# A fused transformer layer: stores of keys and values on GpSimd's queue, and another order of the first batch

### Which function is being tuned?

```python
x = x + attention_with_rotary_and_bias(layernorm(x), layernorm(ctx), gate)   # layer 0
x = x + tanh(layernorm(x) @ W1 @ W2 @ W3 + bias)
x = x + attention(layernorm(x), ctx, ctx, mask)                             # layer 1
x = x + mixture_of_8_experts_top2(layernorm(x))
# x is (4, 256, 128), ctx is (4, 1601, 128), float32; 16 heads of 8, 1601 keys
```

### Which lines change?

The stores of keys and values, 52 transfers in all, move from SyncE's program to GpSimd's, each chunk's behind the split of that chunk. The token loads of chunks 2 and 3 of the first batch move there too. The first sample is written in banks 0 to 3, ahead of the first scores, and made before the reciprocal deviations of chunks 2 and 3 are spread; these now go to banks 4 and 5, behind the first two units. Some side work of the first batch moves by up to three slots, and in later batches VectorE's and GpSimd's split of the queries comes later. The shift of the first batch is loaded ahead of the last part of chunk 1, and the loads of the second batch are in another order.

```diff
--- before.py
+++ after.py
@@ slots of the first batch @@
-        first = {0: (0, 2), 6: (0, 3), 23: (1, 0), 27: (1, 1), 40: (1, 2), 46: (1, 3)}
+        first = {2: (0, 2), 8: (0, 3), 23: (1, 0), 27: (1, 1), 40: (1, 2), 46: (1, 3)}
-SPREAD_X_AT = ((0, 11), (0, 14))
-QUERIES_AT = ((0, 13), (0, 16))
+SPREAD_X_AT = ((0, 14), (0, 17))
+QUERIES_AT = ((0, 15), (0, 18))
 TURN_RSTD_AT = {(0, 22): 1, (1, 6): 2, (2, 6): 3}
-CENTRE_X_AT = ((0, 18), (0, 20))
+CENTRE_X_AT = ((0, 19), (0, 21))
@@ TensorE @@
-                for bank in (LOW, HIGH):
-                    fill(bank, "sample", j, c)
+                if j == 0:
+                    pe.wait_ge(qa_scaled, 3)
+                else:
+                    for bank in (LOW, HIGH):
+                        fill(bank, "sample", j, c)
-                    for half, bank in enumerate((LOW, HIGH)):
+                    for half, bank in enumerate((2 * c, 2 * c + 1) if j == 0 else (LOW, HIGH)):
...
+                            last.then_inc(first_made if j == 0 else made[bank], 1)
...
-            for k in range(KEY_STEPS[1]):
+            for k in range(2):
                 keys(0, 1, k)
-            pe.wait_ge(rs_ready, 3)
-            pe.wait_ge(qa_scaled, 3)
-            for n in (2, 3):
-                spread_rstd(n, n).then_inc(r_spread, 1)
             for c in range(2):
                 sample(0, c)
             turn_maxima(0)
+            keys(0, 1, 2)
             for u in range(2):
-
-                pe.wait_ge(cn_ready, 3 + u)
                 scores(u)
+
+            pe.wait_ge(rs_ready, 3)
+            for n in (2, 3):
+                pe.wait_ge(cn_ready, n - 1)
+                spread_rstd(n + 2, n).then_inc(r_spread, 1)
+            pe.wait_ge(cn_ready, 4)
@@ SyncE @@
-            def store_keys(b, n):
-                c, s = NC * b + n, n % 2
-                (t0, t1), (k_0, k_1) = CHUNKS[n], CHUNK_KEYS[n]
-                sp.dma_start(G["k_dram"][0, b, :, :, k_0:k_1], kp0[:, s, :, 0:k_1 - k_0]).then_inc(k0_out[s], 16)
-                bank, _ = last_values(n)
-                sp.wait_ge(seen[bank], side.of(bank, "v", b, n))
-                sp.dma_start(G["v_dram"][1, b, :, t0:t1], v1s[:, s, 0:t1 - t0]).then_inc(v1_out[s], 16)
-                sp.wait_ge(lo1, c + 1)
-                sp.dma_start(G["k_dram"][1, b, :, :, k_0:k_1], kp1[:, s, :, 0:k_1 - k_0]).then_inc(k1_out[s], 16)
-                if n == NC - 1:
-                    sp.dma_start(G["v_dram"][0, b], v[:, b % 2]).then_inc(v0_out, 16)
...
-            load_tokens(0)
+            for n in range(2):
+                load_tokens(n)
             sp.dma_start(xtok[:, 0:2, :], G["x_tok"][:, 0:2, :]).then_inc(xtok_in, 16)
             load_turned_chunk(0, 0)
             sp.dma_start(x[:, 0:SQ], G["x_t"][:, 0:SQ]).then_inc(x_in, 16)
             load_tables(0)
-            load_tokens(1)
             load_turned_chunk(0, 1)
             load_tables(1)
             load_bias(0)
-            load_tokens(2)
-            load_tokens(3)
-            load_turned_chunk(0, 2)
-            load_turned_chunk(0, 3)
+            for n in (2, 3):
+                load_turned_chunk(0, n)
             sp.wait_ge(gaps_set, 2)
             place_keys(0, 0)
-            place_keys(0, 1)
-            load_shift(0)
             load_bias(1)
             load_tables(2)
+            place_keys(0, 1, (0, 1))
+            load_shift(0)
+            place_keys(0, 1, (2,))
             sp.dma_start(xtok[:, 2:XT, :], G["x_tok"][:, 2:XT, :]).then_inc(xtok_rest_in, 16)
             sp.dma_start(x[:, SQ:NT], G["x_t"][:, SQ:NT]).then_inc(xrest_in, 16)
             load_bias(2)
-            store_keys(0, 0)
-            store_keys(0, 1)
             load_token_rows(1)
             sp.dma_start(G["pick"][:], G["pick_in"]).then_inc(pick_in, 16)
             place_keys(0, 2)
             store_rstd(1)
+            load_rstd_tiles(1)
             place_keys(0, 3)
-            load_rstd_tiles(1)
+            load_rstd(1)
             load_turned(1)
-            load_rstd(1)
             load_token_rows(2)
-            store_keys(0, 2)
-            store_keys(0, 3)
             load_queries_of(1)
...
@@ GpSimd @@
+            def store_keys(b, n):
+                c, s = NC * b + n, n % 2
+                (t0, t1), (k_0, k_1) = CHUNKS[n], CHUNK_KEYS[n]
+                pool.wait_ge(lo0, c + 1)
+                pool.dma_start(G["k_dram"][0, b, :, :, k_0:k_1], kp0[:, s, :, 0:k_1 - k_0]).then_inc(k0_out[s], 16)
+                bank, _ = last_values(n)
+                pool.wait_ge(seen[bank], side.of(bank, "v", b, n))
+                pool.dma_start(G["v_dram"][1, b, :, t0:t1], v1s[:, s, 0:t1 - t0]).then_inc(v1_out[s], 16)
+                pool.wait_ge(lo1, c + 1)
+                pool.dma_start(G["k_dram"][1, b, :, :, k_0:k_1], kp1[:, s, :, 0:k_1 - k_0]).then_inc(k1_out[s], 16)
+                if n == NC - 1:
+                    pool.dma_start(G["v_dram"][0, b], v[:, b % 2]).then_inc(v0_out, 16)
...
             power_of(*CHUNKS[0])
             x_power(0, 0, 2)
             ones_of_keys(0, 0, H8 // 2)
+            for n in (2, 3):
+                load_tokens(n)
             power_of(*CHUNKS[1])
             pool.memset(v[:, 0].rearrange("p t h c -> p (t h c)"), 1.0).then_inc(values_set, 1)
             pool.memset(v1s[:].rearrange("p s t h c -> p (s t h c)"), 1.0).then_inc(values_set, 1)
             parts(0, 0)
+            store_keys(0, 0)
             pool.memset(zeros[:], 0.0).then_inc(zeroed, 1)
+            parts(0, 1)
+            store_keys(0, 1)
             power_of(CHUNKS[2][0], KT)
-            parts(0, 1)
             ones_of_keys(1, 0, H8)
             pool.memset(v[:, 1].rearrange("p t h c -> p (t h c)"), 1.0).then_inc(values_set, 1)
             parts(0, 2)
+            store_keys(0, 2)
             x_power(1, 2, XT)
             power_of_rows(1)
             parts(0, 3)
+            store_keys(0, 3)
             for b in range(1, NB):
                 for n in range(NC):
                     norm_context(b, n)
@@ -908,13 +917,16 @@
                     look_at_mask(0)
                 for n in range(NC):
                     parts(b, n)
+                    store_keys(b, n)
+                    if b == NB - 1 and n == 1:
+                        query_parts(0)
...
-                    query_parts(b - 2)
+            query_parts(1)
@@ VectorE @@
-                bank = (4, 5, 2, 3)[n]
+                bank = 4 + n % 2
...
             rest_of_queries(0)
+            norm_context(1)
             both_values(0, 0, 0)
-            norm_context(1)
             low_queries(0)
+            rotate_keys(0, 1)
+            for c in range(2):
+                sample_maxima(0, c)
+            make_shift(0)
             token_stats(2)
             token_stats(3)
             deviations(CHUNKS[2][0], KT)
-            rotate_keys(0, 1)
             for k in range(2):
                 both_values(0, 1, k)
             for n in (2, 3):
                 norm_context(n)
-            for c in range(2):
-                sample_maxima(0, c)
-            make_shift(0)
             keys(0, 2)
...
+                keys(j + 1, 0)
+                keys(j + 1, 1)
                 if j > 1:
                     query_parts(j - 2)
-                keys(j + 1, 0)
-                keys(j + 1, 1)
```

More of the change, by code:

```diff
@@ L251, in main_path @@
             "gate_exp", "gate_step", "expert_sum"))
+        first_made, first_seen = sem("first_sample"), sem("first_maxima")
         least_ready, lowest_ready = sem("least_ready"), sem("lowest_ready")
@@ L379, in sample @@
                         if h == H8 - 1:
-                            last.then_inc(made[bank], 1)
+                            last.then_inc(first_made if j == 0 else made[bank], 1)
             def turn_maxima(j):
-                for bank in (LOW, HIGH):
-                    pe.wait_ge(seen[bank], side.of(bank, "sample", j, 1))
+                if j == 0:
+                    pe.wait_ge(first_seen, 4)
+                else:
+                    for bank in (LOW, HIGH):
+                        pe.wait_ge(seen[bank], side.of(bank, "sample", j, 1))
                 fill(LOW, "maxima", j)
@@ L628, in load_tokens @@
                 t0, t1 = CHUNKS[n]
[L629 to L633, removed]
+                sp.dma_start(tok[0:TS, t0:t1, :], G["ctx"][0, TS * t0:TS * t1].rearrange("(t p) d -> p t d", p=TS)).then_inc(tok_in[n], 16)
             def load_token_rows(b):
@@ L665, in load_rstd_tiles, with place_keys @@
                 sp.dma_start(rs_t[:], G["r_dram"][b].rearrange("(t p) -> t p", p=TS)).then_inc(rt_in, 16)
-            def place_keys(b, n):
+            def place_keys(b, n, which=(0, 1, 2)):
                 c, s = NC * b + n, n % 2
@@ L671, in place_keys @@
                     sp.wait_ge(scores_ready, UB * (b - 1))
-                for part, done in enumerate((hi0, mid0, lo0)):
-                    sp.wait_ge(done, c + 1)
+                for part in which:
```

(28 more changed lines are left out.)

### What did one profiled run look like?

How to read it: one execution, slowest core, us unless ns; L and a number is a source line. 1 busy time by engine, 2 the same in 40 slices (tenths; PEclk the granted TensorE clock), 3 DMA queues, 4 the chain that set the end, 5 groups by cost and what they waited for, 6 DMA issues and landing times.

```text
span 651.4 us, 15145 instructions
## 1 busy us (share of the span) xinstructions
PE 561.3 (86%) x6326; PEld 278.2 (43%) x6326; DVE 277.1 (43%) x711; ACT 431.1 (66%) x486; POOL 142.4 (22%) x149
## 2 busy tenths in 40 slices
PE   4665896999979996999999999999999999999643
PEld 3432453545434553445555445434443443443231
DVE  5732742483754424544242243134344343433333
ACT  1224554866747773777778897998789869888400
POOL 5552622354436003541011000100000000000000
PEclk9867997999979997999999999999999999999856
DMA  6366264438755700445370066039016501000000
GB/s 166 94 186 178 71 218 168 104 115 243 226 157 146 264 26 5 138 130 179 83 189 28 27 147 141 27 82 230 4 46 144 133 10 53 2 1 10 1 0 12
DMA packets 54185, 68.12 MB, mean 105 GB/s; under 512 B 13347, under 2 KB 45551, under 8 KB 54112
## 3 DMA queue, kind: packets, MB, share of 16 engines
q1 hardware_dynamic: 50528, 59.29, 32.8%
q0 software_dynamic: 1280, 6.56, 3.4%
q10 hardware_dynamic: 2304, 1.25, 0.7%
HBM read 35.20 MB, written 18.83 MB: 83 GB/s over the span
## 4 chain that ended last, share of the span: by engine, by line
PE 53%; issue 14%; ACT 10%; SPq 7%; DMA 7%; DVE 7%; POOL 1%; ACTq 0%; POOLq 0%; DVEq 0%
PE ps L430 19%; PE ps L414 10%; ACT probs L941 8%; PE ps L408 7%; DMA k_scratch<-k_parts 4%; PE ps L360 4%; SPq L676 2%; PE ps L545 2%; SPq L699 1%; DMA ctx_tokens<-in_ctx 1%; PE ps L352 1%; PE ps L479 1%; PE ps L466 1%; DMA mask_q<-in_mask 1%; PE ps L472 1%
## 5 line engine op out<-in xcount | busy, mean ns | idle before, releaser
L941 ACT ACTIVATE probs<-ps 124x1024 f32<-124x1024 f32 (+1 forms) x416 | 399.8, 1024 | 110.7 <-PE ps L414 109.0
L430 PE MATMUL ps<-probs,values 124*9 124x256 f32 (+1 forms) x3328 | 221.4, 384 | 1.4 <-DVE out_sums L1268 1.3
L414 PE MATMUL ps<-q_side,k_side 63*124 63x256 bf16 (+1 forms) x1664 | 164.5, 283 | 13.0 <-ACT probs L941 11.2
L414 PEld LDWEIGHTS ps<-q_side,k_side 63*124 63x124 bf16 (+1 forms) x1664 | 98.1, 133 | 88.4 <-ACT probs L941 58.7
L430 PEld LDWEIGHTS ps<-probs,values 124*9 124x9 f32 (+1 forms) x3328 | 71.0, 90 | 94.1 <-issue 40.5
L408 PE MATMUL ps<-bias_g,bias_w 64*124 64x512 bf16 (+1 forms) x416 | 88.0, 419 | 25.5 <-ACT probs L941 22.0
L408 PEld LDWEIGHTS ps<-bias_g,bias_w 64*124 64x124 bf16 (+1 forms) x416 | 28.1, 131 | 69.3 <-ACT probs L941 45.3
L870 POOL TENSOR_TENSOR post_rstd<-post_rstd,power 128x2 f32<-128x2 f32 x12 | 8.4, 704 | 167.0 <-DVE post_rstd L1316 167.0
L967 ACT ACTIVATE k<-ps,columns_sb 128x496 f32<-128x496 f32 (+2 forms) x16 | 9.5, 594 | 48.2 <-PE ps L354 30.4
L1188 DVE SCALAR_TENSOR_TENSOR k_swapped<-ps,beta_products,k_sin_sb 32x496 f32<-32x496 f32 (+2 forms) x64 | 40.4, 631 | 0.9
L829 POOL DMA_DIRECT2D mask_q<-in_mask x16 | 9.1, 570 | 141.4 <-DVE checks L1247 141.4
(11 more groups left out here) (190 smaller groups left out, 481.6 us busy)
## 6 DMA issues: line engine op xcount, KB each, us to landing
k_side<-k_scratch SPq DMA_DIRECT2D x24, 400.2 KB, 9.0
k_side<-k_parts SPq DMA_DIRECT2D x48, 124.0 KB, 2.4
k_scratch<-k_parts SPq DMA_DIRECT2D x16, 372.0 KB, 4.1
v_scratch<-values SPq DMA_DIRECT2D x4, 936.0 KB, 8.1
values<-v_scratch SPq DMA_DIRECT2D x4, 936.0 KB, 14.4
v_scratch<-v SPq DMA_DIRECT2D x12, 288.0 KB, 3.4
mask_q<-in_mask POOLq DMA_DIRECT2D x8, 400.5 KB, 3.9
mask_q<-in_mask POOLq DMA_DIRECT2D x8, 400.0 KB, 3.5
```

Source lines behind the costliest of these rows:

```text
L414: last = pe.matmul(ps[0:width, bank, SQ * i:SQ * (i + 1)], kst[rows, j % 2, 2 * g + i, at], qst[rows, j % 2, 2 * g + i, :], start=not bias ...
L430: last = pe.matmul(ps[32 * i:32 * i + VC, ACC + g // 2, SQ * (g % 2):SQ * (g % 2) + SQ], v[0:rows, j % 2, t, h, :], p[0:rows, u % 4, SQ * ...
L941: act.activation(p[0:rows, u % 4, :], ps[0:rows, s:s + 2, :].rearrange("p a n -> p (a n)"), ACT.Exp)\
```

### How long did it take before?

| | before |
|---|---|
| median of 3 runs | 655.69 us (654.56 to 656.54) |
| profiled execution, its own time | 653.17 us |
| span of the profile | 651.4 us |
| PE, ACT, DVE, POOL busy | 561.3, 431.1, 277.1, 142.4 us |
| granted clock, mean | 0.939 |
| DMA queue of the hardware | 59.29 MB, 32.8% of 16 engines |
| DMA queue of software | 6.56 MB, 3.4% of 16 engines |

### What was expected?

The prediction took the start as bound by order, not work: ScalarE waits for stores queued on SyncE. Gains 8.2 + 5.6 + 1 + 2 = 16.8 us, less 4 us, left about 13 us: 642.7 us, range 633 to 652.

### What happened to the run time?

Change in run time: -3.0%.

The changed kernel took 635.58 us (median of 4 runs, 635.35 to 636.33) against 655.82 us before (median of 4 runs): a ratio of 0.9695, 95% interval 0.9678 to 0.9712, or 20.2 us less. The span of the profile fell from 651.4 to 634.5 us, which is 16.9 us: the profiled execution of the kernel before took 653.17 us, less than the median. The traces thus show about 17 of the 20.2 us.

A forecast was written before the change was run, and what follows sets the result against it.

The forecast's parts named there:

- The bound: ScalarE waits for a store before it may reuse the key buffer: Second layer's keys at the start: chunk c waits until chunk c-2's store lands; ScalarE stands 17.5 us in 3 waits.
- The first two waits: ScalarE's two long store waits at the start: both expected to go, worth about 8.2 us and up to 5.6 us.
- The first sample's earlier place: First batch: sample no longer behind 3.06 us of matmuls, but those and the norms follow the first scores; 1 us gained.
- A shorter SyncE queue later: Later batches: a shorter SyncE queue gives perhaps 2 us.
- The cost of 52 issues on GpSimd: GpSimd's queue: 52 stores at a mask load's 570 ns cost 29.6 us, of which 4 us reach the keys.
- The strongest way to the other side: GpSimd's stores delay every batch's key parts by all 29.6 us, against 16.8 gained: 668.5 us; chance of slower 0.10.

### Why was the prediction right in direction and short in size?

**What caused the result.** Two independent moves make the gain of 20.2 us (655.82 to 635.58 us, ratio 0.9695). The main one is that the stores of keys and values no longer stand in SyncE's program behind loads: with only the stores moved to GpSimd the kernel took 639.62 us against 652.78, 13.2 us less. The second is that GpSimd no longer stands at the split of the second layer's queries ahead of the next batch's norms: moved alone it gave 5.8 us (646.94 us), and added to the stores 7.2 us (632.38 against 639.62). Stores and split together, with the first batch left as it was, had a ratio of 0.9683, the whole effect.

The prediction gave 642.7 us and a range of 633 to 652, so the time lies inside, but part of the gain came from a place that it did not count.

**The bound: ScalarE waits for a store before it may reuse the key buffer.** Right. Before, it stood 17.5 us in three such waits; with the stores on GpSimd it had none. The first store of keys went out at 45.2 us before and at 24.9 us with the stores alone moved. They then also landed sooner, and the place in a program and the queue were not changed one without the other. But with their old times to landing (8.00 and 17.69 us) the two stores that held ScalarE first would still have landed at about 34.3 and 79.1 us (an estimate), where ScalarE asked for them at 46.4 and 100.4 us.

The Trainium skill, "DMA: Bandwidth & Descriptors", section "Issuing engines are not separate DMA queues", says that issuing from several engines at once saves only the sequencer's time to initiate a DMA, usually small beside the DMA. That the engines are shared is in line with these runs: the median time to landing of the largest key stores was 4.1 us from SyncE and 4.5 from GpSimd. The gain was not small, though: 13.2 us. What the move changed most is when a store starts, as it stands in its engine's program behind all that is ahead of it. The issues of the 52 stores by themselves took 43.4 us on SyncE before and 38.2 on GpSimd after, and their time is no measure of the gain.

**The first two waits, counted as 8.2 + 5.6 = 13.8 us.** Too much. These were all of TensorE's idle time in two windows; TensorE stood 7.1 and 5.0 us for ScalarE at these waits. With the stores alone moved, unit 26 of the 416 units (a unit is one step of scores, exponential and product), which is behind both waits, came 6.6 us earlier, and unit 60 7.9; in the whole changed kernel 4.3 and 5.5. Most of what the first wait gave was taken by another wait behind it. With the stores alone moved, the lead is 6.8 us at unit 11 and 1.8 at unit 14: ScalarE now waits 3.7 us for GpSimd there (until 70.8 us) and TensorE 4.3 us for VectorE (until 71.8).

In the changed kernel the stores on GpSimd and the new order of the first batch also work against each other. That order alone, with the stores still on SyncE, started unit 14 at 67.5 us, 10.9 earlier than before, and the changed kernel with its stores put back on SyncE at 68.0; the changed kernel itself started it at 72.8. GpSimd issues two stores there ahead of the power for chunks 2 and 3, which starts at 42.17 us and with the stores back on SyncE at 38.29, and unit 2 follows at 50.7 us instead of 47.0. Then the new order gives back more: the changed kernel needed 28.9 us from unit 14 to unit 26, where the kernel before needed 27.6 with its store wait and the stores alone 22.8. There the preparation of the first batch's later queries and `x`, moved one to three slots, comes close together, and TensorE waits 2.8 us for VectorE; which move costs how much was not tested.

The late start and the half clock behind it do not explain the loss. TensorE started 5.7 us later in the changed kernel: its first matmul waited until 12.22 us instead of 6.49, because the second chunk of tokens now goes out ahead of the first rows of `x`, and VectorE waited 5.6 us for those before it scaled the weights. The granted clock was 0.50, the lower of TensorE's two levels (1.2 GHz), from 20 to 50 us. But with the new order of the first batch alone TensorE started as late (12.25 us), had 0.50 from 20 to 40 us too, and was 10.9 us ahead of the kernel before at unit 14. From 40 to 50 us its clock was 0.83 and the changed kernel's 0.50, while TensorE worked 9.14 us there and 7.11 in the changed kernel; how much of the 4.8 us between 68.0 and 72.8 is that clock stays open. The windows of the kernel before, of the changed kernel and of the new order alone (PE, PEld, DVE, ACT, POOL, clock, DMA, GB/s), each kernel in its fence:

```profile
20.00:30.00 10.00, 5.86 (x11) 2.98 (x12) 7.26 (x26) 2.26 (x6) 4.91 (x6) 0.82 0.42 109
30.00:40.00 10.00, 5.06 (x52) 4.14 (x50) 4.99 (x9) 1.64 (x3) 8.18 (x4) 0.67 0.29 76
40.00:50.00 10.00, 8.59 (x52) 4.09 (x52) 2.22 (x4) 2.96 (x3) 2.15 (x2) 0.66 0.87 285
```

```profile
20.00:30.00 10.00, 6.24 (x14) 2.96 (x13) 6.69 (x15) 2.88 (x7) 5.69 (x9) 0.50 0.39 92
30.00:40.00 10.00, 5.70 (x42) 3.28 (x42) 7.29 (x27) 1.74 (x3) 7.75 (x10) 0.50 0.78 233
40.00:50.00 10.00, 7.11 (x32) 5.07 (x34) 2.03 (x5) 1.94 (x2) 9.37 (x6) 0.50 0.88 287
```

```profile
20.00:30.00 10.00, 6.32 (x14) 2.96 (x12) 6.69 (x15) 2.88 (x7) 5.40 (x9) 0.50 0.41 98
30.00:40.00 10.00, 6.15 (x44) 3.57 (x46) 7.32 (x28) 1.74 (x3) 6.62 (x6) 0.50 0.81 223
40.00:50.00 10.00, 9.14 (x73) 5.96 (x70) 1.60 (x3) 4.90 (x5) 7.68 (x3) 0.83 1.03 262
```

**The first sample's earlier place, counted as 1 us.** Not found in the changed kernel. The first exponential starts at 42.2 us instead of 42.5 (40.7 with the new order of the first batch alone), but the third one, which now stands behind the spread, starts at 50.7 instead of 45.4. Beside the stores and the split the whole new order of the first batch adds nothing: ratios of 0.9695 and 0.9735 with it, 0.9683 without. Alone it is worth 6.3 us (648.91 against 655.21 us), but that is the same early waits for stores, which either move takes away: 12.5 of their 13.5 us were gone with it alone.

**A shorter SyncE queue later, counted as 2 us.** Right in kind, too small. Between units 60 and 76 the changed kernel gained 4.3 us and the stores alone 5.6. The third wait for a store stood there, 4.0 us long before, and the granted clock was 0.84 and 0.82 from 180 to 200 us before, against 1.00 from 170 to 190 in the changed kernel.

**The cost of 52 issues on GpSimd, counted as 29.6 us, of which 4 reach the keys.** The issues cost 38.2 us, as a store of keys takes 729 or 825 ns and not the 570 of a mask load. With the stores alone moved, ScalarE's waits for GpSimd grew from 7.8 to 14.6 us in the first 250 us; how much of that reached the end was not measured by itself, but the 13.2 us gained have it in. The forecast of the stores' effect, 8.2 + 5.6 + 2 - 4 = 11.8 us, came close to 13.2 by luck: the early waits gave 7.9 us by unit 60 and not 13.8, and the later batches 5.6 by unit 76 and not 2, of which 2.2 were gone again by unit 120.

**The step that failed** is the list of what the change moves. The split of the queries was in the diff and got no term, and the kernel before showed what it held up: GpSimd stood 17.3 us at the split, and TensorE waited 5.7 us for the norm behind it. It is worth 5.8 to 7.2 us, about what separates the 13 us forecast from the 20.2 measured.

**The strongest way to the other side,** all of GpSimd's issue time reaching the keys, did not come: it would have made the kernel 12.8 us slower, and with the stores alone moved it took 13.2 less. GpSimd was busy 142.4 us before and 181.0 after, of a span of over 630, but in the first 60 us its issues did hold up other work, as told above.

### What carries over to other kernels?

Read a diff for every line that changes place, also those its subject doesn't name, and look in the trace before for what stands behind each of them in its engine's program: the longest wait may belong to a line that merely stands in front. A store that frees a buffer belongs in the program of an engine that reaches it early; its place counted for more here than its issue cost. Behind such a store look at what the new engine's program holds up in its turn. Two edits that remove the same wait don't add, so each should be measured without the other.

### What did the runs show of the hardware?

GpSimd's time to issue a DMA differed by kind, in the changed kernel: on average 556 ns for a mask load in 128 rows of 3.2 KB, 635 ns for a chunk of values in 128 rows of 0.6 or 2.3 KB, 777 ns for all values of a batch in 128 rows of 7.5 KB, and 729 and 825 ns for the two stores of keys, both cut in 384 runs of 248 to 992 bytes. Tokens in runs of 512 bytes took 572 ns in 113 runs, 1517 in 372 and 1751 in 496. Neither the bytes nor the number of runs alone tells the time. SyncE issued the same stores of keys in a median of 606 and 597 ns, but its longest took 6397 ns, while no store of keys on GpSimd took over 867 ns in the kernels measured.

A step of VectorE grew beside a fill by GpSimd: the one on 124x4 numbers ahead of the power took 0.17 us before, and 2.42 us in the changed kernel, where it started at 13.39 us, in the midst of GpSimd's fill of `k_side` (13.00 to 15.78), and ended 0.03 us after it. The two variants with that order of the first batch and the stores on SyncE show the same 2.42 us.

The Trainium skill, "SBUF — State Buffer", section "SBUF: two separate sides", warns that a DMA issued from GpSimd can starve of descriptors while VectorE copies float32 within SBUF. Its part "A bandwidth-pool intuition that's wrong (but worth ruling out)" gives an example in which such a DMA goes from about 620 ns to about 3100 ns. No run here shows a stretch of that size in the issue of a store: with the stores alone moved, the medians of the key stores were 727 and 837 ns and the longest 867.
